# The clip of the third layer's exponentials, moved from GpSimd to VectorE

### Which function is being tuned?

```python
scores = einsum('bhnd,bhjcd->bhnjc', q, kc) / sqrt(Dh)      # j: 8 chunks, c: 128 in a chunk
scores = clip(scores, -10.0, 10.0)
scores = where(mask == 0, -10.0, scores)
attn = softmax(scores, axis=-1)                             # within one chunk
ctx = einsum('bhnjc,bhjcd->bhnd', attn, vc)                 # summed over the chunks
out = layernorm(ctx @ Wo.T + bo + x) * gamma + beta
x = layernorm(x + out)
```

### What was edited?

The stage `clip` is taken out of GpSimd's list and put into VectorE's, with the same operation, tile and semaphores. The planner's time for it goes from 1.15 us on GpSimd to 0.66 us on VectorE, so the planner places it among VectorE's other stages and lays down a new order for all engines.

```diff
-                vp=0.7, ..., edm=1.2, lw=3.0),
-    "pool": dict(clip=1.15, ad=1.35, res=2.35, eps=1.1),
+                vp=0.7, ..., edm=1.2, lw=3.0, clip=0.66),
+    "pool": dict(ad=1.35, res=2.35, eps=1.1),
...
         @block.gpsimd
-                elif name == "clip":
-                    b, i, p = key
-                    tile = pair[:, 2 * (seq.unit_no[2, b, i] % 2) + p, :]
-                    for h in (2 * p, 2 * p + 1):
-                        pool.wait_ge(*freed(("sc", 2, b, i, h)))
-                    nc.gpsimd.tensor_scalar(tile, tile, math.exp(CLIP), math.exp(-CLIP), ALU.min, ALU.max).then_inc(s_clip, 1)
...
         @block.vector
+                elif name == "clip":
+                    b, i, p = key
+                    tile = pair[:, 2 * (seq.unit_no[2, b, i] % 2) + p, :]
+                    for h in (2 * p, 2 * p + 1):
+                        dve.wait_ge(*freed(("sc", 2, b, i, h)))
+                    nc.vector.tensor_scalar(tile, tile, math.exp(CLIP), math.exp(-CLIP), ALU.min, ALU.max).then_inc(s_clip, 1)
```

More of the change, by code:

```diff
@@ L58 @@
     "dve": dict(mul=1.25, hn=1.0, xadd=1.12, xadd1=1.26, stat=2.25, gam=4.34, norm=2.15, top=1.4, tau=1.28, dm=0.4,
-                vp=0.7, top1=1.3, dm1=0.25, vm1=0.65, l1=1.35, lo=1.2, vb=1.13, mxr=1.17, mrl=0.2, mto=0.1, mu=0.62, absn=0.6, abs8=0.65, edm=1.2, lw=3.0),
-    "pool": dict(clip=1.15, ad=1.35, res=2.35, eps=1.1),
+                vp=0.7, top1=1.3, dm1=0.25, vm1=0.65, l1=1.35, lo=1.2, vb=1.13, mxr=1.17, mrl=0.2, mto=0.1, mu=0.62, absn=0.6, abs8=0.65, edm=1.2, lw=3.0, clip=0.66),
+    "pool": dict(ad=1.35, res=2.35, eps=1.1),
     "sp": dict(gx=0.5, rowd=0.5, rho=0.5, edge=0.5, adjn=0.5, absd=0.5, abl=0.5, ld=0.5, st=0.5, stack=1.0, mrd=0.5,
```

### What does the profiler show before the change?

The page is one execution under the profiler, slowest core; times in us unless marked ns, Lnnn a source line. Parts: engine busy times, 40 slices in busy tenths (PEclk is TensorE's granted clock), DMA queues, the critical chain, the costliest instruction groups (busy, mean ns, idle before and its releaser), DMA issues.

```text
span 2055.0 us, 30464 instructions
## 1 busy us (share of the span) xinstructions
PE 1733.1 (84%) x10360; PEld 672.3 (33%) x10360; DVE 1622.5 (79%) x2811; ACT 1173.9 (57%) x2115; POOL 588.0 (29%) x413
## 2 busy tenths in 40 slices
PE   3467669877889999898989889898989898988877
PEld 1124224323433334333423333332423343322312
DVE  5998798988999789887999789878988676264361
ACT  4101224435665676457665766557655776698585
POOL 6000175422350144204340244104340343154000
PEclk9778789988999999999999999999999999999959
DMA  7562532443144422542244413552153303210210
GB/s 277 181 225 83 165 113 73 143 134 119 47 134 134 151 60 83 159 150 82 67 149 134 119 54 101 144 165 57 58 154 93 98 16 93 73 47 17 72 41 11
DMA packets 144952, 219.81 MB, mean 107 GB/s; under 512 B 10080, under 2 KB 86368, under 8 KB 144800
## 3 DMA queue, kind: packets, MB, share of 16 engines
q1 hardware_dynamic: 143648, 213.68, 34.2%
q10 hardware_dynamic: 1152, 4.19, 0.5%
HBM read 177.61 MB, written 40.11 MB: 106 GB/s over the span
## 4 chain that ended last, share of the span: by engine, by line
PE 47%; DVE 23%; issue 10%; ACT 8%; DMA 8%; POOL 3%; SPq 1%; DVEq 0%; ACTq 0%; POOLq 0%
DVE ring L1140 10%; PE psX L1502 8%; PE psX L1528 8%; PE psX L1409 7%; PE psX L1503 7%; ACT psX L1030 4%; PE psX L1510 4%; PE psX L1464 3%; DVE psX L1330 3%; DMA parts_d<-hilo 3%; ACT pair L1054 2%; PE psX L1486 2%; DMA ks<-parts_d 2%; POOL pair L895 2%; DVE ring L1305 2%
## 5 line engine op out<-in xcount | busy, mean ns | idle before, releaser
L1140 DVE SCALAR_TENSOR_TENSOR ring<-rho,cj,edges 128x1024 f32<-128x1024 f32 x512 | 679.8, 1375 | 46.6 <-DMA edges<-edge_d 20.2
L1054 ACT ACTIVATE pair<-psX 128x512 f32<-128x512 f32 x1024 | 548.4, 600 | 291.0 <-PE psX L1503 290.4
L895 POOL TENSOR_SCALAR pair<-pair 128x1024 f32<-128x1024 f32 x256 | 329.7, 1293 | 699.0 <-ACT pair L1054 698.7
L1502 PE MATMUL psX<-qs,ks 96*128 96x512 f16 (+1 forms) x1024 | 399.6, 390 | 61.1 <-DVE chunk L1358 17.2
L1503 PE MATMUL psX<-absent,identb 128*128 128x512 fp8e4 x1024 | 396.9, 388 | 0.0
L1409 PE MATMUL psX<-ring,vp 128*32 128x512 f32 x2048 | 287.4, 683 | 92.3 <-DVE ring L1140 85.2
L1330 DVE CUSTOM_DVE_ANT_0 psX<-psX,absrow 128x1024 f32<-128x1024 f32 x256 | 309.4, 1235 | 47.5 <-PE psX L1486 47.4
L1030 ACT ACTIVATE psX<-psX,mcol 128x1024 f32<-128x1024 f32 x256 | 279.2, 1091 | 98.2 <-DVE mcol L1330 97.3
L1528 PE MATMUL psX<-pair,vals 128*32 128x512 f32 x2048 | 274.4, 606 | 4.0 <-ACT den_log L1065 1.8
L1502 PEld LDWEIGHTS psX<-qs,ks 96*128 96x128 f16 (+1 forms) x1024 | 100.6, 98 | 432.0 <-issue 204.6
L905 POOL TENSOR_TENSOR U<-U,chunk 128x512 f32<-128x512 f32 x112 | 164.0, 1465 | 214.2 <-DVE chunk L1358 209.5
(11 more groups left out here) (127 smaller groups left out, 1531.3 us busy)
## 6 DMA issues: line engine op xcount, KB each, us to landing
edges<-edge_d SPq DMA_DIRECT2D x128, 512.0 KB, 3.4
rho<-rows_d SPq DMA_DIRECT2D x64, 512.0 KB, 5.1
absrow<-absent_d SPq DMA_DIRECT2D x64, 256.0 KB, 2.6
xb<-xs_d SPq DMA_DIRECT2D x32, 512.0 KB, 4.1
parts_d<-hilo SPq DMA_DIRECT2D x32, 512.0 KB, 5.1
xs_d<-xb SPq DMA_DIRECT2D x24, 512.0 KB, 3.2
qs<-parts_d SPq DMA_DIRECT2D x48, 256.0 KB, 3.9
ks<-parts_d SPq DMA_DIRECT2D x48, 256.0 KB, 4.1
```

Of the source, the lines that this page charges most:

```text
L895: nc.gpsimd.tensor_scalar(tile, tile, math.exp(CLIP), math.exp(-CLIP), ALU.min, ALU.max).then_inc(s_clip, 1)
L1054: nc.scalar.activation(pair[:, 2 * (m % 2) + h // 2, (h % 2) * HALF:(h % 2 + 1) * HALF], slot(use), ACT.Exp)\
L1140: nc.vector.scalar_tensor_tensor(g_buf(stage), rho_buf(("rho", b, h)), cj[:, b % 2, jt, h:h + 1], edges[:, e % EDGES, :], ALU.max, ALU.mul ...
L1502: mm(o, ks[l][0:n_rows, h, jt * P:(jt + 1) * P], qs[l][0:n_rows, h, cols], start=True, stop=False)
```

### What were the times without the change?

| | before |
|---|---|
| median of 3 runs | 2049.32 us |
| the profiled execution | 2056.79 us |
| its span in the profile | 2055.0 us |
| VectorE (DVE) busy | 1622.5 us, 79% |
| TensorE (PE) busy | 1733.1 us, 84% |
| ScalarE (ACT) busy | 1173.9 us, 57% |
| GpSimd (POOL) busy | 588.0 us, 29% |
| chain that ended last | PE 47%, DVE 23%, issue 10%, ACT 8%, DMA 8%, POOL 3% |

### What was expected?

VectorE and TensorE were taken to bound the kernel together; about 175 us added less some 50 returned gave +126 us on VectorE, 110 before 1600 us, a little under half lengthening the run: 2098 us, between 2045 and 2150.

### Did it help?

The edit cost 3.3% of the run time.

The kernel after the change takes 2117.72 us (median of 4 runs, 2114.43 to 2126.72), against 2048.78 us for the kernel before in the same comparison: ratio 1.0327, 95% interval 1.0303 to 1.035, so about 69 us more. The profiled execution's span went from 2055.0 to 2112.6 us: 57.6 of the 69 us, as the one profiled before (2056.79 us) was longer than the four that were timed and the one after (2114.43 us) the shortest of its four.

The account below looks back on a forecast made before the run.

Parts of the forecast that it names:

- the forecast's mechanism: Clips leave GpSimd, which is not a bound, and add 256 passes to VectorE, lengthening the run by about 50 us.
- VectorE bounds the overlapped batches, so that its added time counts: From second batch to last, VectorE and TensorE bound together; VectorE busy 357 and 354 of 400 us in two stretches.
- A clip takes 684 ns on VectorE, 175 us for 256: Clips on VectorE, timed by its nearest 128x1024 pass, add about 175 us, some 150 where VectorE is about 88% busy.
- About 50 us come back, as collisions with the clips go: VectorE's passes shorten without GpSimd's clips: about 29 us on the products, 20 us on other passes over SBUF.
- Net +126 us on VectorE: VectorE's added clips less the time that comes back: about +126 us, some 110 of it before 1600 us.
- A little under half of it lengthens the run, the rest is taken by idle time: Of 110 us added before 1600 us, about 50 lengthen the run; part of VectorE's some 170 us idle takes work.
- a fixed order: Part of VectorE's idle time is waits for TensorE, transfers and ScalarE in a fixed order of instructions, which stay.

### Why the prediction came near, and where its steps failed

The kernel became 69 us slower (2048.78 to 2117.72); 50 us slower was forecast, 2098 us with a range of 2045 to 2150. The direction and the range held, in part by luck, as the main cause of the outcome was not in the forecast: **the planner, told of the clip on VectorE, lays down a new order, and in it VectorE's passes over SBUF (the on-chip memory that holds the exponentials, the products and the sums) lie beside the sums that GpSimd still makes.** With the old order kept and only the clip moved to VectorE, the kernel took 2074.59 us, 24 us more than the kernel before beside it (2051.11 us); that is all of the forecast's mechanism, and half of its 50 us. The new order made it 43 us more again. When GpSimd's sums were cut to 32 of 512 columns, the two orders came to 2056.85 and 2068.24 us, 11 us apart instead of 43, so some 32 of the 43 us are collisions with these sums (28 by the ratios to the kernel before beside them).

- *VectorE bounds the overlapped batches, so that its added time counts.* Right in kind. Over four middle batches the change makes VectorE busy 66.0 us longer and the stretch 44.2 us longer.
- *A clip takes 684 ns on VectorE, 175 us for 256.* The median was 684 ns, as in the pass that it was taken from. The mean was 805 ns and the 256 took 206 us, since single clips took up to 1760 ns beside a sum of GpSimd, and up to 2594 ns beside its other addition, of a 128x1024 tile (2.3 us alone). What was left out is that a pass over SBUF put on VectorE collides with what GpSimd keeps: 31 us.
- *About 50 us come back, as collisions with the clips go.* Right for VectorE's other passes: their durations, added up over the run, fell by 56.0 us (1824.1 to 1768.1), of which 18.7 are the first layer's products, for which 29 were forecast. Collisions with GpSimd's clips did cost more than that: with these clips cut to 32 of 1024 columns in the kernel before, VectorE's busy time fell by 68.6 us and the kernel took 1990.17 us, 61 less than the 2051.11 us of the kernel before in that comparison; and with the clip moved in the old order the durations of the other passes fell by 81.5 us. The new order gave part of it back. Take as long the passes of VectorE over 300 ns above the median of their group: their time above the medians, in four batches, was 48.0 us before, 20.4 us with the clip moved in the old order, and 50.2 us in the changed kernel, 34.2 on other passes and 16.0 on the clips.
- *Net +126 us on VectorE.* It measured +126.8 us: 206 of the clips, less 56.0, less some 23 us by which neighbouring passes overlap more than before and which busy time counts once (a product that started at 575.91 us and took 1.28 us, for one, ended after the next pass had started at 577.10). The forecast had neither the overlap nor the clips' own collisions, and the two cancelled: that the sum agrees to 1 us is luck.
- *A little under half of it lengthens the run, the rest is taken by idle time.* The failed step: it treated all added time alike. In the old order the moved clip added 32.8 us to VectorE's four batches and 12.3 us to their length, over a third of it and so near the forecast's share, as its idle time fell by 20.5 us; the new order added a further 33.2 us, and the length grew by 31.9 us, with the idle time as it was (73.7 and 72.5 us). Together two thirds of the 66.0 us lengthened the stretch. Why the idle time fell with the clip's move and not again was not isolated.
- *The order of the instructions.* The forecast spoke of a fixed order and did not ask what the new one would put beside GpSimd's remaining work. With the new order and the clip on GpSimd as before, the kernel took 2141.77 us, 91 us more than the kernel before, though VectorE had no added pass; a part of these 91 us are waits, as VectorE's idle time over the four batches rose by 26.7 us. In that order the clip's move to VectorE gains 24 us.

The Trainium skill ("SBUF — State Buffer", section "Who interferes with whom") says that a VectorE instruction with two SBUF inputs contends with a GpSimd instruction that reads SBUF, that one in a mode that uses both of VectorE's port pairs contends with GpSimd, where the one that issues second blocks fully, and that one with at most one SBUF input outside those modes does not contend. The trace agrees: all 42 long passes of the changed kernel in four batches overlap a GpSimd pass, and none is among the row maxima, which read PSUM and one SBUF tile (1271 ns at most, median 1227).

Two things stay open. With the sums cut to 32 columns the new order still costs 11 us over the run. In four batches it is 15.7 us, with VectorE's idle time alike in both orders (76.2 and 76.4 us): 9.5 us are collisions with that other addition of GpSimd, which was not cut, and some of the rest is that seven passes more fall in the new order's stretch; the run outside these batches was not followed up. And with the clips on VectorE cut to 32 columns the new order took 2067.97 us, as much as with the sums cut (2068.24), though the two cuts free VectorE by different amounts, 62.8 and 30.2 us over four batches. The first left VectorE idle for 114.3 us there instead of 72.5, 30.8 of it waiting for the DMA of the first layer's rows; so VectorE's busy time alone does not set the length, and what does was not isolated.

### What carries over to other kernels?

Where a planner orders the engines from a table of times, moving a stage changes two things, and they are to be measured apart: keep the old order with the stage moved, and the new order with the stage where it was. Before VectorE is given a pass that reads and writes SBUF, look up what GpSimd will still run beside it; here the excess of VectorE's long passes fell by 27.6 us over four batches with the old order, and was back where it had been when the sums that stayed on GpSimd came to lie next to VectorE's passes over SBUF. In these kernels a mean well above its median in a group of VectorE (a clip's 805 ns over 684) was the mark of such collisions, and the pass that lay beside the long ones named the partner.

### What did the runs show of the hardware?

GpSimd's clips, off the chain that ended last but for 3%, cost VectorE at least 68.6 us of busy time and the kernel 61 us (what their cut to 32 columns gave back, the shorter waits of TensorE for them included): a fifth of their own 329.7 us was VectorE's too. A collision lengthened both sides: GpSimd's sum took 1260 ns at its shortest and 1640 in the median in the changed kernel, 1305 in the old order with the clip on VectorE; a clip beside it took 1.76 us instead of 0.68. The time of a collision stands in the trace as a longer pass and not as idle time. The row maxima, passes of VectorE that read PSUM and one SBUF tile, kept their time beside the same sums (1205 to 1271 ns).
